# Earlier edge-attribute transfers, regrouped sort copies, node stages in two halves, and bf16 edge counts with the tile innermost

### What does this kernel compute?

```python
edge_index = jnp.stack([src, dst])
x = _layernorm(x + _L0_gnn_ref(x, edge_index, W, src_attn, dst_attn))              # GAT, 8 heads
x = _layernorm(x + _L1_gnn_ref(x, edge_index, edge_attr_8, Wq, bq, ..., gamma, beta))  # attention by src
x = _layernorm(x + _L2_gnn_ref(x, edge_index, Wl, Wr, att, bias))                  # GATv2 by dst, elu
x = _layernorm(x + _L3_gnn_ref(x, edge_index, edge_weight, edge_attr_50, W_f1, ...))   # filter network
```

### Which lines change?

- `count_windows`: the sixteen attribute transfers are issued by ScalarE here, at the program's start, no longer in the sort. Comparisons take 16 tiles at once, on bf16 numbers, with the tile as the innermost index; TensorE sums 512 columns at a time against a tile of ones.
- `count_edges`: comparisons of 16 tiles in bf16, the tile innermost, so that TensorE reads each tile with a stride of 16 elements.
- `sort_by_src`: one weight load and one ScalarE copy per turn, in two buffers; five groups of four row copies per turn (2,080 rows, the spare ones clear) instead of four groups and 128 rows behind.
- `node_stage`: loads, products and results have two block buffers; VectorE works on two halves (4 and 3 windows) of a block in alternation, step by step.

```diff
 def count_edges(m, which, first_ranks):
-    U = 8
+    U = 16
...
-                        dve.tensor_tensor(hot_hi[:, k], across(m.column[:, 0:NT], U), wide(hi[:, at], NT),
-                                          ALU.is_equal)
-                        dve.tensor_tensor(hot_lo[:, k], across(m.column[:], U), wide(lo[:, at], P),
-                                          ALU.is_equal).then_inc(hots_ready, 1)
+                        dve.tensor_tensor(hot_hi[:, k], node16[:, 0:NT, :], across(hi16[:, at], NT), ALU.is_equal)
+                        dve.tensor_tensor(hot_lo[:, k], node16[:], across(lo16[:, at], P), ALU.is_equal
+                                          ).then_inc(hots_ready, 1)
...
-                            ins = pe.matmul(ps[0:NT, 0, 0:P], hot_hi[:, k, u, :], hot_lo[:, k, u, :],
+                            ins = pe.matmul(ps[0:NT, 0, 0:P], hot_hi[:, k, :, u], hot_lo[:, k, :, u],
                                             start=False, stop=False)
...
 def count_windows(m, which):
+            @block.scalar
+            def _(act):
+                for j in range(CHUNKS):
+                    act.dma_start(m.attr_rows[:, j * m.F:(j + 1) * m.F].rearrange("f (g p) -> f g p", p=P),
+                                  m.args["edge_attr_50"].rearrange("f (g j p) -> f j g p", j=CHUNKS, p=P)[:, j]
+                                  ).then_inc(m.attr_moved, 16)
...
+                def add_up(k, first, last):
+                    for n, (a, z) in enumerate(cuts):
+                        ins = pe.matmul(ps[:, n, 0:(z - a) * U], ones16[:],
+                                        hot_hi[:, k, a:z, :].rearrange("p w u -> p (w u)"), start=first, stop=last)
+                    return ins
...
 def sort_by_src(m, next_rank):
-                def turn(g, first):
-                    for b in range(SLOTS):
-                        if not first:
-
-                            sp.wait_ge(weights_ready, (g - 1) * SLOTS + b + 1)
-                        sp.dma_start(weight[:, b],
-                                     m.args["edge_attr_8"][:, bass.ds((g * SLOTS + b) * (STEP * H), STEP * H)]
-                                     ).then_inc(weight_in[b], 16)
-                        copy_tiles(m, sp, row, g * SLOTS + b, copied)
...
+                def turn(g, par, first, last):
+
+                    until(sp, weights_ready, g - 1)
+                    sp.dma_start(weight[:, par], m.args["edge_attr_8"][:, bass.ds(g * (CHUNKS * H), CHUNKS * H)]
+                                 ).then_inc(weight_in[par], 16)
+                    for n in range(m.copies):
+                        copy_tiles(m, sp, row, g * m.copies + n, copied)
...
-                act.wait_ge(rec_in, 16)
-                for j in range(CHUNKS):
-                    act.dma_start(m.attr_rows[:, j * G * P:(j + 1) * G * P].rearrange("f (g p) -> f g p", p=P),
-                                  m.args["edge_attr_50"].rearrange("f (g j p) -> f j g p", j=CHUNKS, p=P)[:, j]
-                                  ).then_inc(m.attr_moved, 16)
...
+def in_turn(one, other):
+
+    for _ in itertools.zip_longest(one, other):
+        pass
...
 def node_stage(m, name, steps, products, asks=(), weights=(), rows=(), features=None,
+    HALF = (slice(0, min(4, NB)), slice(min(4, NB), NB))
...
+        x = [s.sb(f"x{b}", [P, NB, D]) for b in range(2)]
+        yT = [s.sb(f"yT{b}", [P, NB * P]) for b in range(2)]
+        bufs = [{n: s.sb(f"{n}{b}", [P, NB, width]) for n, width in (("y", D), *buffers)} for b in range(2)]
...
+                def turn(g, b):
+                    for h in range(2):
+                        until(sp, done[h], g - 1)
...
+                    for n, product in enumerate(products):
+                        for h in range(2):
+
+                            pe.wait_ge(given[h], g * NPROD + n + 1)
+                            product(views[b][h], pe).then_inc(made[h], 1)
...
+                    def link(ins):
+                        ch.mark(ins)
+                        yield
+                        ch.settle()
...
+                    dve.wait_ge(x_in[b], (g - b) * (n_in // 2) + n_in)
+                    until(dve, stored[b], (g - b) * (n_out // 2))
+                    yield from steps(v)
...
+                def turn(g, b):
+                    in_turn(half(g, b, 0), half(g, b, 1))
+                by_pairs(dve, NI, turn)
```

More of the change, by code:

```diff
@@ L17 @@
+import itertools
 import numpy as np
@@ L107, in pairs_ahead, with by_pairs @@
         body(g, g % 2, False, g == count - 1)
+def by_pairs(eng, count, body):
+    pairs = count // 2
+    body(0, 0)
+    body(1, 1)
+    if pairs > 1:
+        with eng.Fori(1, pairs) as h:
+            body(h * 2, 0)
+            body(h * 2 + 1, 1)
+    if count % 2:
+        body(count - 1, 0)
 class Machine:
@@ L326, in count_windows @@
     nc, T, NT, ps = m.nc, m.T, m.NT, m.ps
-    U = 8
+    U = 16
     field = 0 if which == BY_SRC else 1
+    cuts = [(a, min(a + 32, NT)) for a in range(0, NT, 32)]
     with stage(m, f"countwin{which}") as s:
@@ L351, in _ @@
                 ch.link(dve.tensor_scalar(hi_i[:], rec[:, :, field], 7, None, ALU.logical_shift_right))
-                ch.link(dve.tensor_copy(hi[:], hi_i[:]))
-                dve.sem_inc(hots_used, 2)
-                with dve.Fori(0, turns) as c:
+                ch.link(dve.tensor_copy(hi16[:], hi_i[:]))
+                for k in range(2):
+                    dve.tensor_tensor(hot_hi[:, k], node16[:], across(hi16[:, k * U:(k + 1) * U], NT), ALU.is_equal
+                                      ).then_inc(hots_ready, 1)
@@ L355, in _ @@
+                with dve.Fori(1, turns) as c:
                     for k in range(2):
[L357 to L360, removed]
+                        dve.wait_ge(hots_used, c * 2 + k - 1)
+                        dve.tensor_tensor(hot_hi[:, k], node16[:], across(hi16[:, bass.ds(c * (2 * U) + k * U, U)], NT),
+                                          ALU.is_equal).then_inc(hots_ready, 1)
@@ L361, in _ @@
                 dve.wait_ge(counted, 1)
-                dve.tensor_copy(m.win_cnt[0:NT, which, 0:1], ps[0:NT, 0, 0:1]).then_inc(total_ready, 1)
+                for n, (a, z) in enumerate(cuts):
+                    last = dve.tensor_reduce(by_row[:, a:z], ps[:, n, 0:(z - a) * U].rearrange("p (w u) -> p w u", u=U),
+                                             AX_X, ALU.add)
+                ch.link(last)
+                ch.link(dve.tensor_tensor(own[:, 0:NT], by_row[:, 0:NT], m.ident[:, 0:NT], ALU.mult))
@@ L370, in _ @@
-                with pe.Fori(0, turns) as c:
+                pe.wait_ge(ones_ready, 1)
+                def add_up(k, first, last):
+                    for n, (a, z) in enumerate(cuts):
+                        ins = pe.matmul(ps[:, n, 0:(z - a) * U], ones16[:],
+                                        hot_hi[:, k, a:z, :].rearrange("p w u -> p (w u)"), start=first, stop=last)
+                    return ins
+                pe.wait_ge(hots_ready, 1)
+                add_up(0, True, False).then_inc(hots_used, 1)
@@ L371, in _ @@
+                pe.wait_ge(hots_ready, 2)
+                add_up(1, False, False).then_inc(hots_used, 1)
+                with pe.Fori(1, turns - 1) as c:
                     for k in range(2):
                         pe.wait_ge(hots_ready, c * 2 + k + 1)
[L374 to L377, removed]
+                        add_up(k, False, False).then_inc(hots_used, 1)
@@ L378, in _ @@
+                pe.wait_ge(hots_ready, turns * 2 - 1)
+                add_up(0, False, False).then_inc(hots_used, 1)
+                pe.wait_ge(hots_ready, turns * 2)
+                add_up(1, False, True).then_inc(counted, 1)
                 pe.wait_ge(total_ready, 1)
-                pe.matmul(ps[0:NT, 1, 0:1], before[0:NT, 0:NT], m.win_cnt[0:NT, which, 0:1], start=True, stop=True
+                pe.matmul(ps[0:NT, 5, 0:1], before[0:NT, 0:NT], m.win_cnt[0:NT, which, 0:1], start=True, stop=True
@@ L825, in turn @@
                     until(act, sent[par], (g - par) * (8 * CHUNKS))
[L826 to L830, removed]
+                    act.wait_ge(weight_in[par], (g - par) * 8 + 16)
+                    act.activation(rec_out[:, par, :, 2:SREC].bitcast(F32),
+                                   weight[:, par].rearrange("p (t c) -> p t c", c=H), ACT.Copy).then_inc(weights_ready, 1)
                 pairs_ahead(act, G, turn)
@@ L877, in _ @@
                 ch = Chain(dve, chain)
+                dve.memset(row[:], 0).then_inc(row_clear, 1)
                 dve.wait_ge(rec_in, 16)
@@ L2164 @@
     pass
+def in_turn(one, other):
+    for _ in itertools.zip_longest(one, other):
+        pass
 def node_stage(m, name, steps, products, asks=(), weights=(), rows=(), features=None,
                turned_in=None, buffers=(), stores=(), also=(), acc=None):
-    nc, NB, NI, F, ps = m.nc, m.NB, m.NI, m.F, m.ps
+    nc, NB, NI, ps = m.nc, m.NB, m.NI, m.ps
+    HALF = (slice(0, min(4, NB)), slice(min(4, NB), NB))
```

(151 more changed lines are left out.)

230 lines of the change are left out of this document (110 added, 120 removed).

### Where does the old version spend its time?

One profiled execution on the slowest core, in us unless ns is written; L12 is line 12 of the kernel. 1 busy time (PEld: TensorE's weight loads), 2 busy tenths in 40 slices (PEclk: granted clock), 3 DMA queues, 4 the chain that ended last, 5 costly groups with the idle time before them and its releaser, 6 DMA issues. The chain is left out here.

```text
span 18172.0 us, 349531 instructions
## 1 busy us (share of the span) xinstructions
PE 11153.0 (61%) x80807; PEld 9488.9 (52%) x80808; DVE 10428.1 (57%) x33932; ACT 3468.1 (19%) x9673; POOL 10301.0 (57%) x10474
## 2 busy tenths in 40 slices
PE   6315555517777666666277777525888861777773
PEld 5214444416666566665266666425666651555553
DVE  9627777724444455555566666566666655555544
ACT  0001111101111111111022222101222221333331
POOL 0017677627777677776066666304777740777770
PEclk9757777655555555555699999758999985888875
DMA  0140000022221233334144444302333332444451
GB/s 8 44 119 8 8 8 8 8 49 37 36 37 36 40 90 90 90 90 83 60 126 125 124 125 125 69 25 63 77 77 77 77 60 57 97 97 97 97 91 30
DMA packets 1430920, 1209.04 MB, mean 67 GB/s; under 512 B 561244, under 2 KB 1282432, under 8 KB 1428998
## 3 DMA queue, kind: packets, MB, share of 16 engines
q0 software_dynamic: 391168, 614.74, 15.6%
q1 hardware_dynamic: 815814, 491.15, 10.8%
q10 hardware_dynamic: 223808, 101.62, 2.0%
HBM read 1119.17 MB, written 133.57 MB: 69 GB/s over the span
## 5 line engine op out<-in xcount | busy, mean ns | idle before, releaser
L1107 POOL DMA_INDIRECT s_rows<-t_xl,s_rec x1760 | 1734.8, 986 | 1549.2 <-DMA s_rec<-src_slots 812.5
L1107 POOL DMA_INDIRECT s_rows<-t_kv,s_rec x1760 | 1717.3, 976 | 1280.8 <-issue 513.3
L2033 POOL DMA_INDIRECT s_rows<-t_h,s_idx x1760 | 1718.6, 976 | 1099.7 <-DMA s_idx<-src_slots 563.8
L793 POOL DMA_INDIRECT rec_by_src<-sort_rec_out,sort_pos_i x1664 | 1713.6, 1030 | 1004.6 <-issue 511.4
L1700 POOL DMA_INDIRECT s_rows<-t_ssrc,s_idx x1760 | 1683.0, 956 | 861.7 <-issue 534.9
L1483 POOL DMA_INDIRECT s_rows<-t_gat,s_rec x1760 | 1729.7, 983 | 601.7 <-issue 535.5
L1385 DVE TENSOR_TENSOR acc<-acc,ps 128x136 f32 (+1 forms) x3520 | 1050.2, 298 | 678.4 <-PE ps L1270 208.7
L1270 PE MATMUL ps<-s_msg,s_sel 128*128 128x136 f32 (+1 forms) x7040 | 1090.8, 299 | 375.7 <-DVE acc L1385 116.8
L1207 PE MATMUL ps<-s_hot,own 128*128 128x128 bf16 x10560 | 1243.5, 231 | 0.0
L861 PE MATMUL ps<-next_rank,sort_hiT 98*128 98x128 f32 x3328 | 623.7, 345 | 946.9 <-ACT sort_hiT L813 945.5
L1270 PEld LDWEIGHTS ps<-s_msg,s_sel 128*128 128x128 f32 x7040 | 919.9, 195 | 487.1 <-issue 297.4
(11 more groups left out here) (402 smaller groups left out, 26324.2 us busy)
## 6 DMA issues: line engine op xcount, KB each, us to landing
s_place<-place_rows SPq DMA_DIRECT2D x2200, 128.0 KB
s_attr<-attr_rows SPq DMA_DIRECT2D x1760, 25.0 KB
s_flags<-flag_rows SPq DMA_DIRECT2D x330, 128.0 KB
attr_rows<-in_edge_attr ACTq DMA_DIRECT2D x16, 2600.0 KB
tile_rec<-rec_rows SPq DMA_DIRECT2D x1792, 2.0 KB
s_rows<-t_ssrc,s_idx POOLq DMA_INDIRECT x1760
s_rows<-t_gat,s_rec POOLq DMA_INDIRECT x1760
s_rows<-t_kv,s_rec POOLq DMA_INDIRECT x1760
```

The lines of the kernel that those rows point to most:

```text
L793: pool.indirect_dma_start(out=m.rec_by_src, out_offset=bass.IndirectOffsetOnAxis(ap=pos_i[:, par, t:t + 1], axis=0), in_=rec_out[:, par, t ...
L1107: pool.indirect_dma_start(out=rows[:, i, t, :], out_offset=None, in_=table, in_offset=bass.IndirectOffsetOnAxis(ap=other, axis=0)).then_in ...
L2033: pool.indirect_dma_start(out=rows[:, i, t, :], out_offset=None, in_=m.t_h3, in_offset=bass.IndirectOffsetOnAxis(ap=idx[:, i // SLOTS, (i ...
```

### What were the times without the change?

| what | value |
|---|---|
| time, median of 3 runs (lowest to highest) | 18135.66 us (18133.41 to 18140.87) |
| the profiled execution's own time | 18174.12 us, span 18172.0 us |
| mean granted TensorE clock | 0.72 of full |
| busy share of the span: PE, DVE, ACT, POOL | 61%, 57%, 19%, 57% |
| window count, edge count (us from the span's start) | 18 to 222, 222 to 662 |
| stage n0, layout, sort | 662 to 895, 895 to 1033, 1033 to 3876 |
| ScalarE's first activation in the sort | 1267.6; "issue" until then |
| windows that hold n2, n3, n4, n5 | 8610 to 9030, 11620 to 12420, 14900 to 15450, 17700 to 18172 |
| VectorE add over 896 columns; mean over 512 and 384 | 1092 ns; 619 ns |

### What was expected?

Bounds: SyncE's issuing in the sort, VectorE's comparisons in the edge counts, one block's round trip in the node stages. Terms 26 - 155 - 150 - 435 = -714 us, so about 17,420 us, between 17,230 and 17,610.

### Faster or slower?

The edit saved 4.3% of the run time.

The changed kernel takes 17,365.29 us (median of 4 runs, 17,356.82 to 17,368.54), 0.9572 of the time before (95% interval 0.956 to 0.9584), some 773 us less. The forecast was 17,420 us. The total hides three terms that missed, so the stages are read first. Each begins with its first transfer or VectorE instruction, the sort with its first load of edge weights, in the two profiled executions, whose spans differ by 811 us (18,172.0 and 17,360.7).

A forecast was written before the change was run, and what follows sets the result against it.

The forecast's parts named there:

- The node term: Node stages: two block buffers and alternating halves cut VectorE's idle time by 655 us, doubled instructions cost 220, together -435 us.
- The charge: Node stages: 1,500 doubled VectorE instructions cost 0.145 us each, +220 us.
- The idle share: Node stages: 56% of VectorE's 1,167 us of idle time in five windows goes, -655 us.
- The edge count: Edge count: packed bf16 halves VectorE's comparisons to about 220 us; TensorE, reading with unpriced stride, taken at 290; -150 us.
- a TensorE three times as slow by its strided reads: Edge count, part of the strongest way to a slower time: strided reads make TensorE three times as slow, +245 us.
- The sort: Sort: the 227 us stall and 173 us tail go, a turn grows from 23.5 to about 25.8 us; -155 us.
- The dearer case: Sort, part of the strongest way to a slower time: a copy group costs 6.5 us, +430 us against now.
- The window count: Window count: its barrier now waits for ScalarE's issuing of the attribute transfers, so it ends about 26 us later, +26 us.

### Why was the prediction right in total and wrong in three of its terms?

**The main cause of the gain is the node stages.** Together, n0 and n2 to n5 fell from 2,386 to 1,658 us, 728 of the 811 us between the two profiled executions. With the two halves of a block run one after the other, all else as in the changed kernel, the time went back to 18,086 us, 721 above the 17,365 of the change. With one block in flight at a time but the halves alternating it was 17,763, 397 above. The two do not add: alternation alone gives 329 us in these stages against before, the second block buffer behind unalternated halves gives nothing, and both together 728. What the buffer saves in waits for loads and stores is lost in sequence to longer instructions and waits for products: VectorE's waits for TensorE in n2 to n5 are 485 us before, 577 in sequence and 232 in alternation. In sequence TensorE is also busy longer on the same matmuls (599 us against 446), at a lower granted clock; its share of the 721 us is open. A buffer without halves at all was not tried.

**The node term: -435 forecast, -728 measured.** The prediction took 56% of VectorE's idle time off and charged 220 us for 1,500 instructions made double, 0.145 us each, since two halves of an addition took 2 x 619 ns where the whole took 1,092. The charge is the step that failed. VectorE was busy 1,185 us in n2 to n5 before and 1,174 after. With the halves in sequence the charge is real: 1,370 us, 185 more than before the change. In alternation the next instruction belongs to the other half and does not wait for the last one, so one starts while the other still ends: two halves of an operation on 896 columns follow at 1.06 us where the sequence needs 1.32. The missing charge makes 231 of the 293 us. The idle share was closer: the prediction took 655 us of 1,167, which it had read from windows wider than the stages; cut to the stages 715 of 1,125 us went, 64%.

**The edge count: -150 forecast, -17 measured.** The forecast was that TensorE, at about 290 us, would still bound a stage in which VectorE needs 220. That packed bf16 halves the comparisons was right: 1,219 ns for 2,048 columns, where 1,024 took 1,217. The Trainium skill ("VectorE: DVE Perf Modes", the perf-mode tier table) gives two-operand bf16 operations this doubled rate; the trace agrees. That TensorE would need about as much as before was the wrong step. The prediction left the stride of 16 elements unpriced and let 290 us stand for it. Strided matmuls alone, fed by nobody, take 235 ns each and contiguous ones of the same shape 58; 1,664 at 235 ns are 391 us, the edge count's TensorE time. The Trainium skill ("SBUF — State Buffer", the section on the DMA port swizzle) says that bf16 can be strided freely up to 8 elements and pays beyond; the trace agrees, with 16 elements and a factor of four; that up to 8 are free, no run here shows. With the edge count of before put back in, the kernel took 17,365.09 us, the same. The prediction had named a TensorE three times as slow by its strided reads as a way to a slower time (+245). It came, with TensorE busy 1.7 times as long, and its 391 us replaced 428 us of VectorE's, so the stage still lost 17 us.

The theory formed on the trace after, that a pause ahead of the edge count lowered TensorE's clock and so its pace, fell: with the attribute transfers put back in the sort the pause shrank from 155 to 17 us, and the matmuls took 392 us all the same. The clock had not been higher before, either. The prediction read "TensorE 228 at full clock" from a row of 1.00, but the matmuls under that row follow at 111 ns with records of 316 ns; contiguous ones of the same shape, run by themselves in the changed kernel, show some 110 and 314 ns at 0.50, 55 and 219 ns at 1.00.

**The sort: -155 forecast, -57 measured.** The mechanism was right, SyncE's issuing. The group of four copies was mis-sized: 4.9 to 5.4 us by the rows, about 5.0 taken, 5.2 measured (a turn of 26.7 us has four groups more than a step of 5.86 had), so a turn is 26.7 and not 25.8 us. The dearer case that the prediction named, a group of 6.5 us for +430, was added up wrongly: five such groups in 104 turns take 3,380 us, some 540 more than 2,839. The prediction counted a fifth group as the price of the change and did not ask what the sort would do without it. With four groups a turn and the remaining 128 rows behind the last turn the kernel took 16,991 us, 374 less than the change: spare copies cost 5.0 us in each of 104 turns (26.7 against 21.7, 520 us) and save a tail of some 165 us; the stage is 357 us longer for them. That is the largest loss that the change contains.

**The window count: +26 forecast, +29 measured.** ScalarE's issuing of the sixteen transfers lasts to 251 us, and the stage's barrier waits for it. Put back in the sort, the transfers cost 62 us in all (17,426.85 us); by the traces the sort pays 213 us and the counts gain 139.

So 17,420 came close by luck, through errors that cancel: the nodes gave 293 us more than forecast, the edge count 133, the sort 98 and the window count 3 less, which leaves 59 us, the gap between 714 forecast and 773 measured. The passes over the edges, which the change does not touch, are 36 us shorter by the two traces; the profiled execution of the kernel before lay just as much above that kernel's median, so this is not shown to be a gain.

### What carries over to other kernels?

Splitting a chain of dependent vector instructions in two halves pays when the halves alternate step by step; run in sequence the same split costs what it was meant to save. A layout that doubles one engine's rate has to be priced at the engine that reads it. When a queue's issuing is the limit, count its instructions per turn before filling a turn up with spare ones. And a clock row is worth checking against the pace of the instructions under it.

### What had not been expected of the hardware

- Strided operands slow TensorE at either clock (235 ns a matmul against 110 and 55; at 1.00 seen for 2 us only), and under a stream of them the granted clock fell from 1.00 to 0.50 with TensorE busy without a break; in the edge count it stayed at 0.50 for 391 us of uninterrupted work, and rose to 1.00 only under contiguous matmuls run behind it.
- VectorE's fixed part of an instruction is hidden behind an instruction that does not depend on it: 1.06 us for two halves against 1.32.
- The granted clock in the rows is not always the pace: the edge count of before shows 1.00 and 316 ns a matmul, and the same code in the changed kernel 0.50 and 317 ns. The contiguous matmuls run behind the edge count, 314 ns at 0.50 and 219 ns at 1.00, say that the row of 1.00 is the one that is off.
